# Retention in halves of 64 tokens on smaller TensorE tiles, with a second state in the middle of the token tile

### What is the reference?

```python
# x, ctx: (16, 512, 512) fp32; 16 heads of 32; weights gate, up (2048, 512), down (512, 2048)
def retention(Q, K, V):                       # K = V = ctx
    q, k, v = xpos(split(Q)), xpos(split(K)), split(V)
    D = gamma[h] ** (n - m) if n >= m else 0  # decay, causal
    scores = einsum('bhsd,bhtd->bhst', q, k) * D
    return einsum('bhst,bhtd->bhsd', scores, v)

def bitlinear(a, w):                          # activations to 8 bits by row, weights to -1, 0, 1
    return act_quant(a) @ weight_quant(w).T

x = x + retention(layernorm(x), ctx, ctx)
n = layernorm(x)
x = x + bitlinear(silu(bitlinear(n, w_gate)) * bitlinear(n, w_up), w_down)
```

### What was edited?

Retention works in halves of 64 tokens. Scores are taken of each half against itself alone (64 keys by 64 queries, weights on 32x64 tiles of TensorE), and the two halves lie on the two halves of the partitions. The second half of the queries gets the first half of the keys through a state MID in the middle of the tile. Masked scores times v work on 64x32 tiles, the state times q on 32x32 tiles, and the state product on 64x32 tiles, one for each half of the tokens. Each of the four kinds has 32 products of 64 columns (state product: 32 columns) where it had 16 of 128 (state product: 32). In the first tile of a sequence the state times q, which wasn't there, has 16 products; in the last tile of a sequence the state product, which wasn't there, has 16.

The state products are written into the banks of up and are moved behind the transposes of k, ahead of the next gate; up half 0 waits until VectorE has read them. VectorE masks one block of 128x1024 where it masked two, and updates the state twice. The attention lies by blocks of heads in four banks, and its transposes put it in order.

Beside that, scales becomes a tensor_tensor, max_h is split by halves with a floor between them, the output of tile s - 1 is finished in step s, round_h and convert_h of tile s move into step s, and the down product goes ahead of the transposes of q and k.

```diff
+SUB = P // 2
...
-FIRST = 4
+FIRST = 3
...
-        causal_sb = sb("causal_sb", [P, 2, 512])
+        causal_sb = sb("causal_sb", [P, 1, GR * SUB])
...
-        sm = sb("sm", [P, HPG, 512])
-        st = sb("st", [P, 2, P])
-        oT = sb("oT", [P, H])
+        sm = sb("sm", [P, HPG, GR * SUB])
+        st = sb("st", [P, 3, P])
+        MID = 2
+        oT = sb("oT", [P, 2, 2 * P])
...
-        oT_ps, on_ps, st_ps, dn_ps = at_ps[:, 0, :], at_ps[:, 1, :], at_ps[:, 2, 0:P], at_ps[:, 0, :]
+        sc_ps, oT_ps = at_ps[:, :, 0:GR * SUB], at_ps[:, :, 0:P]
+        on_ps, dn_ps = at_ps[:, 1, :], at_ps[:, 0, :]
+        st_ps = [gu_ps[:, 1, 512 * h:512 * h + P] for h in range(2)]
...
-                n, t = s + LAG, s - 2
+                n, t = s + LAG, s - 1
+                if t.exists():
+                    transpose_h(t)
+                if n.exists() and (n + 4).exists():
+                    load_ctx(n + 4)
+                if (n - 1).exists():
+                    transpose_xq(n - 1)
+                if n.exists() and (n + 4).exists():
+                    load_x(n + 4)
                 if t.exists():
                     wait(sp, y_done, t.times(1, 1))
                     sp.dma_start(out_tiles[t.times(1, 0)], yb[:, t.k % 2, :]).then_inc(out_stored[t.k % 2], 16)
-                if (s - 1).exists():
-                    transpose_h(s - 1)
-                if n.exists() and (n + 4).exists():
-                    load_ctx(n + 4)
-                    load_x(n + 4)
-                if (n - 1).exists():
-                    transpose_xq(n - 1)
 
 
 
...
-                wait(pool, attn_done, n.times(1, -1))
+                wait(pool, state_product, n.times(1, -1))
...
-                a.activation(oT[:, :], oT_ps, ACT.Copy).then_inc(attn_copied, 1)
+                a.activation(oT[:, :, :].rearrange("p u (b n) -> p b u n", b=4),
+                             oT_ps.rearrange("p b (u n) -> p b u n", u=2), ACT.Copy).then_inc(attn_copied, 1)
...
-                n, t = s + LAG, s - 1
-                if t.exists():
-                    round_h(t)
+                n = s + LAG
                 if s.exists():
                     silu(s, 0)
-                if t.exists():
-                    convert_h(t)
                 if (n + 1).exists():
                     ln1_apply(n + 1)
+                if (n - 1).exists():
+                    ln2_apply(n - 1)
                 if s.exists():
                     silu(s, 1)
-                if (n - 1).exists():
-                    ln2_apply(n - 1)
                 if n.exists():
                     copy_attn(n)
                 if (n - 1).exists():
                     round_x(n - 1)
+                    convert_x(n - 1)
+                if s.exists():
+                    round_h(s)
                 if (n + 1).exists():
                     copy_qk(n + 1)
-                if (n - 1).exists():
-                    convert_x(n - 1)
+                if s.exists():
+                    convert_h(s)
 
...
-            def mask_scores(n, pair):
+            def mask_scores(n):
 
                 if n.i is None and n.k == 0:
                     dve.wait_ge(causal_loaded, 16)
                 wait(dve, attn_done, n.times(1, 0))
-                wait(dve, scores_done, n.times(4, 4))
-                v.tensor_tensor(sm[:, 2 * pair:2 * pair + 2, :], at_ps[:, 2 * pair:2 * pair + 2, :],
-                                causal_sb[:, :, :], ALU.mult).then_inc(masked, 1)
+                wait(dve, scores_done, n.times(1, 1))
+                v.tensor_tensor(sm[:, :, :], sc_ps, causal_sb[:, :, :].to_broadcast([P, HPG, GR * SUB]),
+                                ALU.mult).then_inc(masked, 1)
 
             def update_state(n):
+
                 c = n.chunk()
-                if c == CH - 1:
-                    return
-                wait(dve, state_product, n.states(c + 1))
+                wait(dve, state_product, n.times(1, 1))
+                wait(dve, attn_done, n.times(1, 0))
                 if c == 0:
-                    v.tensor_copy(st[:, 0, :], st_ps).then_inc(state_updated, 1)
+                    v.tensor_copy(st[:, MID, :], st_ps[0]).then_inc(state_mid, 1)
                 else:
-                    v.tensor_tensor(st[:, c % 2, :], st_ps, st[:, (c - 1) % 2, :], ALU.add).then_inc(state_updated, 1)
+                    v.tensor_tensor(st[:, MID, :], st_ps[0], st[:, (c - 1) % 2, :], ALU.add).then_inc(state_mid, 1)
+                if c < CH - 1:
+                    wait(dve, state_mid, n.times(1, 1))
+                    v.tensor_tensor(st[:, c % 2, :], st_ps[1], st[:, MID, :], ALU.add).then_inc(state_updated, 1)
 
...
-                v.tensor_scalar(sgu[:, n.k % 4, :], wdq[:, GATE:UP + 1], astep[:, n.k % 8:n.k % 8 + 1], None,
+                v.tensor_tensor(sgu[:, n.k % 4, :], wdq[:, GATE:UP + 1], astep[:, n.k % 8:n.k % 8 + 1].to_broadcast([P, 2]),
                                 ALU.mult).then_inc(gu_scales, 1)
...
-            def max_h(t):
-                wait(dve, prod_done, t.times(2, 2))
-                v.tensor_reduce(pmax[:, :], pr[:, t.k % 2, :], AX.X, ALU.max,
+            def max_h(t, half):
+
+                wait(dve, prod_done, t.times(2, half + 1))
+                v.tensor_reduce(pmax[:, half:half + 1], pr[:, t.k % 2, 1024 * half:1024 * (half + 1)], AX.X, ALU.max,
                                 apply_absolute_value=True).then_inc(pmax_done, 1)
+
+            def floor_h(t):
+
+                slot = t.k % 4
+                wait(dve, gu_scales, t.times(1, 1))
+                wait(dve, pmax_done, t.times(2, 1))
+                v.tensor_scalar(hfloor[:, :], pmax[:, 0:1], sgu[:, slot, 1:2], 1e-5 / QMAX,
+                                ALU.mult, ALU.max).then_inc(hfloor_done, 1)
 
             def scale_h(t):
                 slot, b = t.k % 4, t.k % 2
-                wait(dve, gu_scales, t.times(1, 1))
-                wait(dve, pmax_done, t.times(1, 1))
-                v.tensor_scalar(hstep[:, :], pmax[:, :], sgu[:, slot, 1:2], 1e-5 / QMAX,
+                wait(dve, hfloor_done, t.times(1, 1))
+                wait(dve, pmax_done, t.times(2, 2))
+                v.tensor_scalar(hstep[:, :], pmax[:, 1:2], sgu[:, slot, 1:2], hfloor[:, :],
                                 ALU.mult, ALU.max).then_inc(hstep_done, 1)
                 wait(dve, hstep_done, t.times(1, 1))
...
-                if (s - 2).exists():
-                    finish(s - 2)
+                if n.exists():
+                    update_state(n)
                 if (n + 2).exists():
                     ln1_stats(n + 2)
                     ln1_wait(n + 2)
@@ -748,21 +765,21 @@
                 if (n + 2).exists():
                     ln1_aggregate(n + 2)
                 if n.exists():
-                    mask_scores(n, 1)
-                    mask_scores(n, 0)
+                    mask_scores(n)
                 if s.exists():
                     product(s, 0)
-                if n.exists():
-                    update_state(n)
                 if (n - 1).exists():
                     scale_x(n - 1)
                 if s.exists():
+                    max_h(s, 0)
+                    floor_h(s)
                     product(s, 1)
+                    max_h(s, 1)
+                    scale_h(s)
                 if n.exists():
                     residual(n)
-                if s.exists():
-                    max_h(s)
-                    scale_h(s)
+                if (s - 1).exists():
+                    finish(s - 1)
                 if n.exists():
...
             def transpose_qk(n):
                 wait(pe, q_rotated, n.times(1, 1))
-
-                wait(pe, state_updated, (n - 1).states(min((n - 1).chunk(), 2) + 1))
                 for g in range(GR):
                     last = nc.tensor.transpose(qT_ps[:, P * g:P * (g + 1)], qr[:, P * g:P * (g + 1)], ident[:, :])
                 last.then_inc(q_transposed, 1)
                 wait(pe, k_rotated, n.times(1, 1))
+                if (n - LAG - 1).exists():
+
+                    wait(pe, prod_done, n.times(2, -2 * LAG))
                 for g in range(GR):
                     last = nc.tensor.transpose(kT_ps[:, P * g:P * (g + 1)], kr[:, n.k % 2, P * g:P * (g + 1)],
                                                ident[:, :])
                 last.then_inc(k_transposed, 1)
 
+            def state(n):
+
+                slot = n.k % 4
+                halves = range(2) if n.chunk() < CH - 1 else range(1)
+                for g in range(GR):
+                    for h in halves:
+                        for j in range(HPG):
+                            r, head = slice(SUB * h, SUB * (h + 1)), slice(P * g + HD * j, P * g + HD * (j + 1))
+                            last = mm(st_ps[h][HD * j:HD * (j + 1), HD * g:HD * (g + 1)], kr[r, n.k % 2, head],
+                                      c_sb[r, slot, head], start=True, stop=True)
+                last.then_inc(state_product, 1)
+
+            def scores(n):
```

(121 more changed lines are left out.)

### What did one profiled run look like?

The page is one execution under the profiler, slowest core; times in us unless marked ns, Lnnn a source line. Parts: engine busy times, 40 slices in busy tenths (PEclk is TensorE's granted clock), DMA queues, the critical chain, the costliest instruction groups (busy, mean ns, idle before and its releaser), DMA issues.

```text
span 1063.5 us, 27580 instructions
## 1 busy us (share of the span) xinstructions
PE 988.8 (93%) x11014; PEld 557.4 (52%) x11014; DVE 848.7 (80%) x1312; ACT 693.1 (65%) x670; POOL 624.1 (59%) x903
## 2 busy tenths in 40 slices
PE   2557999999999999999999999999999999999985
PEld 2434555555555555555555555555555555555532
DVE  4887878897888878888888888788888888888752
ACT  5785666766676667666666666676666766666552
POOL 4766556765665566566655665576557656666200
PEclk9988999999999999999999999999999999999999
DMA  9922344434443444343434443444444434442223
GB/s 365 382 55 55 85 97 104 100 92 92 102 94 88 105 91 101 88 107 92 102 86 100 100 96 90 100 98 97 91 100 96 101 90 100 96 100 51 61 64 70
DMA packets 201282, 111.34 MB, mean 105 GB/s; under 512 B 171344, under 2 KB 171344, under 8 KB 200144
## 3 DMA queue, kind: packets, MB, share of 16 engines
q1 hardware_dynamic: 201168, 109.61, 41.2%
HBM read 50.86 MB, written 16.78 MB: 64 GB/s over the span
## 4 chain that ended last, share of the span: by engine, by line
PE 85%; DVE 8%; DMA 3%; ACT 2%; issue 2%; SPq 0%; DVEq 0%; ACTq 0%
PE gu_ps L867 21%; PE gu_ps L858 19%; PE at_ps L881 19%; PE at_ps L817 7%; PE at_ps L842 5%; PE at_ps L848 4%; PE at_ps L793 3%; PE at_ps L797 2%; PE at_ps L804 2%; DVE pmax L622 2%; PE at_ps L830 2%; DMA ffn<-in_w_gate_t 1%; DMA stage_up<-ffn 1%; DVE ffn L617 1%; ACT ffn L467 1%
## 5 line engine op out<-in xcount | busy, mean ns | idle before, releaser
L858 PE MATMUL gu_ps<-wgu,xqT 128*128 128x512 bf16 x1024 | 243.9, 381 | 6.5 <-ACT ffn L442 5.7
L881 PE MATMUL at_ps<-stage_up 128*128 128x512 bf16 x1024 | 234.5, 383 | 13.7 <-DMA stage_up<-ffn 13.7
L867 PE MATMUL gu_ps<-wgu,xqT 128*128 128x512 bf16 x1024 | 244.5, 382 | 0.0
L447 ACT ACTIVATE ffn<-ffn,hqs 128x2048 f32<-128x2048 f32 x64 | 128.2, 2003 | 128.4 <-DVE hqs L634 128.4
L617 DVE TENSOR_TENSOR ffn<-gu_ps,ffn 128x1024 f32<-128x1024 f32 x128 | 155.7, 1217 | 67.9 <-PE gu_ps L867 67.9
L344 POOL TENSOR_TENSOR ve<-mv,eps 128x1 f32<-128x1 f32 x64 | 15.4, 241 | 327.1 <-DVE mv L595 327.1
L442 ACT ACTIVATE ffn<-gu_ps,sgu 128x1024 f32<-128x1024 f32 x128 | 141.7, 1107 | 71.6 <-PE gu_ps L858 59.9
L858 PEld LDWEIGHTS gu_ps<-wgu,xqT 128*128 128x128 bf16 x1024 | 100.1, 98 | 130.2 <-ACT ffn L442 7.2
L881 PEld LDWEIGHTS at_ps<-stage_up 128*128 128x128 bf16 x1024 | 100.6, 99 | 124.2 <-DMA stage_up<-ffn 15.6
L568 DVE TENSOR_TENSOR sm<-at_ps,causal_sb 128x1024 f32<-128x1024 f32 x128 | 148.5, 1199 | 6.3 <-PE at_ps L817 6.2
L867 PEld LDWEIGHTS gu_ps<-wgu,xqT 128*128 128x128 bf16 x1024 | 90.5, 98 | 112.7 <-issue 13.6
(11 more groups left out here) (77 smaller groups left out, 1369.3 us busy)
## 6 DMA issues: line engine op xcount, KB each, us to landing
x_sb<-in_x SPq DMA_DIRECT2D x64, 256.0 KB, 2.6
c_sb<-in_ctx SPq DMA_DIRECT2D x64, 256.0 KB, 2.8
out<-ffn SPq DMA_DIRECT2D x64, 256.0 KB, 2.1
tab<-in_tables SPq DMA_DIRECT2D x8, 512.0 KB, 12.0
ffn<-in_w_gate_t SPq DMA_DIRECT2D x4, 1024.0 KB, 11.7
stage_up<-in_w_up_t SPq DMA_DIRECT2D x4, 1024.0 KB, 18.7
ffn<-in_w_down_t SPq DMA_DIRECT2D x4, 1024.0 KB, 8.1
xqT<-xq SPq DMA_TRANSPOSE x64, 2.4
```

The lines of the kernel that those rows point to most:

```text
L447: a.activation(pr[:, t.k % 2, :], pr[:, t.k % 2, :], ACT.Copy, scale=hqs[:, t.k % 2:t.k % 2 + 1], bias=MAGIC).then_inc(h_rounded, 1)
L858: last = mm(gu_ps[:, 0, 512 * c:512 * (c + 1)], xqT[:, t.k % 4, k, :], wg[:, k, 1024 * half + 512 * c:1024 * half + 512 * (c + 1)], start= ...
L867: last = mm(gu_ps[:, 1, 512 * c:512 * (c + 1)], xqT[:, t.k % 4, k, :], wu[:, k, 1024 * half + 512 * c:1024 * half + 512 * (c + 1)], start= ...
L881: last = mm(dn_ps, hqT[:, t.k % 2, k, :], wd[:, k, :], start=(k == 0), stop=(k == KB - 1))
```

### How fast was the old version?

| | |
|---|---|
| median of 3 runs | 1065.2 us (1063.36 to 1067.57) |
| the profiled execution | 1065.28 us, span 1063.5 us |
| PE busy | 988.8 us (93%), 11014 matmuls |
| PEld busy (weight loads) | 557.4 us (52%) |
| DVE busy | 848.7 us (80%) |
| ACT busy | 693.1 us (65%) |
| POOL busy | 624.1 us (59%) |
| chain that ended last | PE 85%, DVE 8%, DMA 3%, ACT 2% |
| granted TensorE clock | 0.99 of full |

### What was expected?

TensorE was taken to bound the kernel where the change acts. Saving 0.75 us over 64 tiles, 48 us, and about 2 us from a shorter end gave 1015 us, 8 in 10 between 992 and 1048.

### What happened to the run time?

New time over old: 1.035, so slower.

The changed kernel takes 1103.9 us (1101.75 to 1104.76) where the kernel before takes 1066.4 us in the runs beside it: ratio 1.035, 95% interval 1.0328 to 1.0378, 37.5 us slower. The prediction was 1015 us.

What follows compares the result with a forecast made beforehand.

Steps and rivals of the forecast that it cites:

- TensorE bounds the kernel: Where the change acts: the chain that ended last is 85% PE, and one group starts where the last ends.
- the four retention groups: On TensorE: from 3.1 us a tile to 2.1 at 8.8 ns a record or 2.5 at 10.5; 0.75 us saved, 48 us.
- some new waits: Silu behind convert_h among them: they may give a little of the saving back; no size given.
- VectorE's work shrank as forecast: VectorE doesn't become the limit: one 1.2 us mask pass goes, scales (1.17 us) can only shrink, one state update is added.
- The strongest way to slower: Small-tile records cost 15 ns for load and issue; 240 take 3.6 us a tile against 3.1, 1097 us; slower overall 0.09.
- the shorter ends: At the kernel's end: about 2 us more saved.

### Why was the prediction wrong?

The main cause of the loss is the edge of the loops, the place where a body of eight tiles ends and starts over. The change reordered the tile so that 64 pairs of short instructions (the state products, 0.7 us) end TensorE's loop body, where 16 long matmuls of the down product (3.45 us) ended it. TensorE then stands still for 4.1 to 4.6 us at each of 6 edges, 26.4 us in all, and works at half clock after it: the tile at the edge takes 22.0 to 24.7 us, where the others in the middle of the span take at most 16.2. With plain copies in place of the transposing transfers, taking the loops of TensorE and VectorE away took 40.9 us off the changed kernel (1083.8 to 1042.9) and 4.8 us off the old one (1061.4 to 1056.6).

- That TensorE bounds the kernel was right. Without loops it is busy for all of the middle, and the time goes by its groups.
- That the four retention groups (scores, masked scores times v, and the two state groups) would fall from 3.1 to about 2.35 us a tile was the first failed step. It took one rate, 8.8 ns for a matmul record in the old state product (32 records in 0.28 us; each fp32 product shows as two records), and spread it, with a margin up to 10.5 ns, over kinds of tiles that no row showed. Measured are 10.9 ns in the new state product, 12.3 in the values, 13.1 in the scores and 13.8 in the state times q, 12.5 ns on average. 240 such records cost 3.0 us, so 0.11 us a tile is saved and 7 us in all, not 48: this step alone is off by 41 us. Break-even was at 13 ns, and the range should have shown how near it was. The new state product shows it best: a record has the same 32 columns as before on half the tile, and takes 10.9 ns where it took 8.8. What sets these rates was not taken apart. The Trainium skill, TensorEngine Tiling (Array Packing), section Performance Considerations, warns of a fixed cost of about 60 cycles for each matmul. That would be 25 ns at 2.4 GHz, an estimate from the page's figure. For small tiles side by side this trace shows less for each record, 10.9 to 13.8 ns, but it agrees in the direction that halving the work of a small instruction does not halve its time.
- That nothing but "some new waits" would come of the new order was the second failed step, and the one that made the kernel slower. The sum has no term for the edge. The diff moved the down product ahead of the transposes and the state products to the end of the body. The old trace already showed small waits for issue at its edges (0.26 us ahead of the gate at one), a sign of something hidden under 3.45 us of queued work. With plain copies, the same order of instructions and only TensorE's edge moved to behind the down product, the changed kernel took 1063.6 us instead of 1083.8. The other way round, also with plain copies, moving the edge of the old kernel to ahead of its down product opened waits of 2.1 to 2.6 us and cost 7.2 us.
- The clock is the second half of the price. During a wait of 4.5 us the granted clock fell to 0.50 (1.2 GHz) and stayed there from about 634 to 644 us, and gate, scores and up took 8.83 us instead of 4.40. The Trainium skill, TensorE: Matmul & The Clock Gate, section Part 1: The HAM clock gate, says that the array's clock is halved after idling; the trace agrees, and after the shorter waits of the moved edge in the old kernel (2.1 to 2.6 us) the clock fell at two of five edges only.
- VectorE's work shrank as forecast (848.7 to 766.7 us), but its loop got an edge of 3.8 to 4.1 us where it had 0.38 to 0.41. With TensorE's edge covered, this held TensorE for 1.6 and 1.2 us at an edge. Taking both loops away gave another 20.7 us (1063.6 to 1042.9). That VectorE's instructions are fetched anew at each edge is what the traces suggest: the packets of the small instruction queue rose from 16 to 42, 8 KB each (0.34 MB in 42), and the new ones come at VectorE's edges, two of them between its last and its first instruction at the edge shown. The trace has 252 instructions in a round of VectorE's body before and 268 after. Why the larger body no longer stays is not shown; no run changed its size or moved it. The Trainium skill, Advanced Engine Details and Errata, section ISA Cache, gives an engine two lines of 256 instructions in its cache. By that figure, as an estimate, a body of 252 lies on two lines at most, while one of 268 could lie across a third and would then have to be fetched again in each round. TensorE's body, with 2837 records of the trace before and 4872 after, is past the 128 KB that the page gives TensorE in both kernels, by an estimate of 64 bytes an instruction from the page's 16 KB for 256, and would be fetched in each round of either. No run shows the size of these lines.
- The strongest way to slower was priced at 1097 us, near the 1103.9, but by another mechanism: 15 ns a record. The records took 12.5 ns on average, so it did not happen, and that 1097 lies near the measured time is chance.
- The account with plain copies: 36.1 us lost by edges (the 40.9 of the changed kernel less the 4.8 of the old one), 13.7 gained by the small tiles, the new order and the shorter ends, 22.4 us slower. In the kernels as they are the change costs 37.5 us. The other 15.1 us come only with the transposing transfers. With them the traces show twelve waits of about 0.5 us inside the body (6.6 us), five more behind the edges (3.5 us), and 51 us at half clock at the six edges against 24. Why the transfers bring them stays open.

### What carries over to other kernels?

When a change reorders a loop body that is written out over several tiles, look at what each engine runs last before the edge: several microseconds of queued long instructions there hide the start over, and short ones expose it. Find the edge as a wait for issue that returns at a fixed distance, and test it by turning the loop round without changing the order. Before trusting a rate of small matmuls, take it from a row of the same tile shape, and compare it with the rate at which the change breaks even.

### What was not expected of the hardware?

- TensorE took about 4 us to start its body over: 4.1 to 4.6 us behind the state products, 0.15 to 0.85 us where 3.45 us of the down product stood ahead, 2.1 to 2.6 us behind 0.9 us of transposes in the old body.
- VectorE's start over took 0.38 to 0.41 us in one kernel and 3.4 to 4.1 us in the other, with 252 and 268 instructions in the body; only in the second do packets of the small instruction queue come at the edges. GpSimd's took 0.32 to 0.36 us in every run.
- With TensorE's and VectorE's programs written out whole, instructions still arrived in time: no wait for issue of TensorE over 0.3 us was left in the changed kernel, at 151 packets and 2.47 MB on the large instruction queue against 164 and 2.69 MB with loops.
- A record on small fp32 tiles costs 10.9 ns (64x32, 32 columns), 12.3 (64x32, 64 columns), 13.1 (32x64) and 13.8 ns (32x32), where the work in one differs by a factor of two.
- A tensor_scalar of two elements on VectorE took 1171 ns on average; the same product as a tensor_tensor took 199 ns. It was not changed alone, and both forms have records of either kind (195 to 1295 ns and 127 to 1072 ns), so the form may not be all of it.
